# Linear attention on one core: who makes the low part of the transposed context rows

**Profile.** The page is one execution under the profiler, slowest core; times in us unless marked ns, Lnnn a source line. Parts: engine busy times, 40 slices in busy tenths (PEclk is TensorE's granted clock), DMA queues, the critical chain, the costliest instruction groups (busy, mean ns, idle before and its releaser), DMA issues. The chain is left out here.

```text
span 1525.0 us, 35403 instructions
## 1 busy us (share of the span) xinstructions
PE 1369.5 (90%) x11119; PEld 1214.6 (80%) x11119; DVE 1246.2 (82%) x2941; ACT 990.7 (65%) x2085; POOL 697.9 (46%) x952
## 2 busy tenths in 40 slices
PE   7899999999999999999529999999987799999994
PEld 6899999999999999999419999999984455555552
DVE  5888888888888888887789999999964677777774
ACT  5788888888888888887418777777743333333231
POOL 3355555555555555554534454444423334343321
PEclk9999999999999999999659999999997999999997
DMA  8678777777787777774155767677656799898960
GB/s 175 164 210 223 217 217 209 217 204 221 213 219 205 221 203 224 205 224 140 56 183 169 234 201 243 208 224 238 195 152 169 185 256 255 249 268 247 250 181 10
DMA packets 174679, 308.17 MB, mean 202 GB/s; under 512 B 13557, under 2 KB 123469, under 8 KB 174634
## 3 DMA queue, kind: packets, MB, share of 16 engines
q1 hardware_dynamic: 165369, 292.42, 67.2%
q0 software_dynamic: 3552, 9.70, 3.1%
q10 hardware_dynamic: 5712, 5.51, 1.0%
HBM read 250.96 MB, written 56.62 MB: 202 GB/s over the span
## 5 line engine op out<-in xcount | busy, mean ns | idle before, releaser
L273 POOL TENSOR_TENSOR ctx_lo<-ctx_first,ctx_hi 125x512 fp32r<-125x512 f32 x192 | 256.1, 1334 | 156.8 <-ACT ctx_hi L513 156.8
L55 PE MATMUL ps_k<-wk_hi,cT_hi 128*128 128x256 f32 x768 | 228.9, 298 | 19.8 <-DVE cT_lo L605 10.3
L629 DVE TENSOR_TENSOR fk_lo<-fk,fk_hi 125x512 fp32r<-125x512 f32 x192 | 184.1, 959 | 63.7 <-ACT fk_hi L521 60.9
L57 PE MATMUL ps_k<-wk_hi,cT_lo 128*128 128x256 f32 x768 | 215.0, 280 | 0.0
L56 PE MATMUL ps_k<-wk_lo,cT_hi 128*128 128x256 f32 x768 | 214.9, 280 | 0.0
L281 POOL TENSOR_TENSOR cT_lo<-cT_in,cT_hi 128x512 fp32r<-128x512 f32 x90 | 120.3, 1336 | 179.3 <-ACT cT_hi L496 179.3
L1172 POOL CAST wo_hi<-wo 128x256 fp32r<-128x256 f32 x231 | 110.8, 484 | 173.5 <-PE ps_h L57 173.5
L55 PEld LDWEIGHTS ps_k<-wk_hi,cT_hi 128*128 128x128 f32 x768 | 145.4, 189 | 34.0 <-issue 27.9
L521 ACT ACTIVATE fk_hi<-fk 125x512 fp32r<-125x512 f32 x192 | 120.6, 628 | 76.8 <-DVE fk L623 76.2
L1288 ACT ACTIVATE ex_h<-ps_h,bias 128x256 f32<-128x256 f32 x231 | 110.1, 477 | 74.1 <-PE ps_h L57 68.4
L57 PEld LDWEIGHTS ps_k<-wk_hi,cT_lo 128*128 128x128 f32 x768 | 145.7, 190 | 0.0
(11 more groups left out here) (328 smaller groups left out, 4279.5 us busy)
## 6 DMA issues: line engine op xcount, KB each, us to landing
ctxT<-squares SPq DMA_DIRECT2D x240, 192.0 KB, 3.2
cT_in<-ctxT SPq DMA_DIRECT2D x60, 768.0 KB, 4.6
ctx_first<-in_ctx SPq DMA_DIRECT2D x63, 672.0 KB
wi<-in_L_ffn_Wi SPq DMA_DIRECT2D x21, 1408.0 KB, 7.3
wo<-in_L_ffn_Wo SPq DMA_DIRECT2D x21, 1408.0 KB, 9.1
cT_back<-ctxT SPq DMA_DIRECT2D x30, 768.0 KB, 5.7
ctx_second<-in_ctx SPq DMA_DIRECT2D x24, 896.0 KB
c_ctx<-in_ctx SPq DMA_DIRECT2D x24, 896.0 KB
```

Of the source, the lines that this page charges most:

```text
L55: nc.tensor.matmul(out, lhs[0], rhs[0], start=start, stop=False)
L57: return nc.tensor.matmul(out, lhs[1], rhs[0], start=False, stop=stop)
L273: nc.gpsimd.tensor_tensor(mem["ctx_lo"][:, j % 3, :, 0:D], rows(j), mem["ctx_hi"][:, j % 3, :, 0:D], ALU.subtract).then_inc(clo_done, 1)
L629: nc.vector.tensor_tensor(fk_lo[:, j % 2], fk[:, j % 2], fk_hi[:, j % 2], ALU.subtract).then_inc(flo_done, 1)
```

**Old kernel.**

| what | value |
|---|---|
| time, median of 3 runs | 1528.15 us (1527.69 to 1529.79) |
| the profiled execution: time, span | 1526.79 us, 1525.0 us |
| TensorE, VectorE, ScalarE, GpSimd busy over the span | 90%, 82%, 65%, 46% |
| `cT_lo` on VectorE, from 100 to 700 us | 83 instructions, mean 942 ns |
| `fk_lo` on VectorE, from 100 to 700 us | 165 instructions, mean 964 ns |
| `cT_lo` on GpSimd, whole span | 90 instructions, 120.3 us |
| `ctx_lo` on GpSimd, whole span | 192 instructions, 256.1 us |
| granted TensorE clock, from 100 to 700 us | 1.00 |

**Computes.**

```python
def _feature_map(x):
    return jnp.where(x > 0, x + 1.0, jnp.exp(x))
q = query @ Wq.T
gate = jax.nn.sigmoid(query @ Wg.T + bg)
kvp = kv @ Wkv.T
k, v = jnp.split(kvp, 2, axis=-1)
...
q = _feature_map(q)        # per head
k = _feature_map(k)        # per head
kv_summary = jnp.einsum('bhsd,bhse->bhde', k, v)
k_sum = k.sum(axis=-2)
z = 1.0 / (jnp.einsum('bhld,bhd->bhl', q, k_sum)[..., None] + EPS)
attn = jnp.einsum('bhld,bhde->bhle', q, kv_summary) * z
out = attn * gate @ Wo.T
```

**Patch.**

`context_low` is taken out of GpSimd's list. VectorE makes `cT_lo` in each step, at the same place of its list as it did in every other one.

```diff
@@ GpSimd's list @@
-            def context_low(p, j):
-                p, j = p + j // JP, j % JP
-                pool.wait_ge(hi_done, p * JP + j + 1)
-                if isinstance(p, int) and p == 1 and j == 0:
-                    pool.wait_ge(lo_done[0], JP // 2)
-                nc.gpsimd.tensor_tensor(squared(cT_lo, j), turned_rows(j), squared(cT_hi, j), ALU.subtract).then_inc(lo_done[0], 1)
-
             def body(p, first, last):
                 for j in range(JP):
-                    if (j + AHEAD_T) % 2 == 0 and not (last and j + AHEAD_T >= JP) and not (first and j + AHEAD_T < JP):
-                        context_low(p, j + AHEAD_T)
                     if not (last and j + AHEAD_K >= JP):
                         row_low(p, j + AHEAD_K)
@@ VectorE's list @@
                         feature(p, j + 1)
-                    if by_hand(p, j + AHEAD_T) or (j + AHEAD_T) % 2 and not (last and j + AHEAD_T >= JP):
+                    if not (last and j + AHEAD_T >= JP):
                         context_low(p, j + AHEAD_T)
```

**Outcome.** Change in run time: +0.76%.

| | before | after |
|---|---|---|
| time, median | 1527.92 us (4 runs) | 1540.24 us (1538.01 to 1541.11, 4 runs) |
| ratio to before | | 1.0076, 95% interval 1.0059 to 1.0094 |
| the profiled execution: time, span | 1526.79 us, 1525.0 us | 1539.55 us, 1537.8 us |
| VectorE, GpSimd busy over the span | 1246.2 us, 697.9 us | 1311.0 us, 568.3 us |

A forecast was written before the change was run, and what follows sets the result against it. The prediction took TensorE to bound the stage, VectorE close behind. Added waits of 16 us less 8 us gave about +8 us, partly hidden, so +6 us in all: 1534 us, range 1518 to 1554 us.

The forecast's parts named there:

- What bounds the stage: Where the change acts, TensorE bounds the stage, busy 95.44 of 100 us, with VectorE close behind at 86.38.
- VectorE's added busy time: 90 moved subtractions add 85 us at 0.94 us each, less about 20 us; VectorE's busy share reaches about 95%.
- TensorE's waits: In 600 us, waits for VectorE's cT_lo and fk_lo (16.3 us) about double; the 7.6 us for GpSimd go.
- The step that failed: Waits of +16 - 8 in 600 us make about +8 us in the stage, part hidden: +6 us in all.
- The odd steps: VectorE's odd steps, already holding attention, gated, residual and norm, each get a subtraction ahead of fk_lo; waits (16.3 us) double.

**Why the prediction was right in direction and too small.**

**The main cause.** The change fills VectorE's in-order list, and it is full because its subtractions and small scalar products stand still beside those of GpSimd. VectorE's busy share went from 86 to 94 of 100 us, its results came later, and TensorE's waits for the low part of the transposed rows rose from 17.4 to 28.0 us in 600. With GpSimd's other subtraction (the plain rows) cut to a sixteenth of its columns, so that the changed kernel had next to no hold-up left, the change cost nothing: 1492.96 us with it, 1495.67 us without. With half of one subtraction of VectorE left out and GpSimd as it is, the changed kernel took 1518.85 us. So the load of the list makes the loss, and hold-ups are the part of it that has no use.

**Two large terms make the small sum.** With VectorE's 90 subtractions added and GpSimd kept as busy as before by a subtraction that nobody reads, the kernel took 1567.43 us, 2.5% above the 1529.45 us of the kernel before, some 38 us. Taking GpSimd's 90 away gave about 27 us of that back, of which some 4 us may be a clock that dipped in three pairs of that kernel. By the median pair, which leaves the dips out, each pair got 2.6 us longer by the one and 1.7 us shorter by the other. The 12 us of the change are the difference. It trades 0.69 us of unhindered VectorE time for 1.3 us of GpSimd time, and GpSimd's time was not free to VectorE.

**What bounds the stage.** The prediction said TensorE, with VectorE close behind. That is true of where the busy time lies, but the two are coupled more closely than it said: with GpSimd's plain-row subtraction cut, the kernel of before and the changed one gained 34 and 47 us, and TensorE reached 99.3 to 99.8 of 100 us. Most of its missing 4 us in 100 came from the hold-ups between VectorE and GpSimd already.

**VectorE's added busy time.** Forecast: 85 us less 20 us of relief, 65 us in sum, and a share of 95%, much of it in VectorE's gap before the features' low part. Measured: 1311.0 - 1246.2 = 64.8 us, and 94%. The gap did take much of it (63.7 us of idle time before, 19.8 after), but what is put there delays what stands behind it. That the sum was met is partly luck. The mean of the transposed rows' subtraction fell from 940 to 823 ns (180 x 0.117 = 21 us) and that of the features' low part from 959 to 934 ns (5 us), 26 us of relief where 20 were forecast. Most of it was given back in a place that I had not looked at: the 64 small scalar products of the summary now fall beside GpSimd's work and went from 14.8 to 33.5 us.

**All hold-ups together did not fall.** Against the durations of the changed kernel with GpSimd's plain-row subtraction cut (689, 686, 218, 350 and 397 ns), VectorE's two subtractions, the summary's scalars, the clipping of the query exponentials and the norm stood still (what the mean lies above those, times the count) for 51.8 + 22.9 + 3.5 + 14.4 + 4.6 = 97 us before, and 47.0 + 24.7 + 22.2 + 14.4 + 0 = 108 us after, although GpSimd worked 130 us less.

**TensorE's waits.** The forecast was that those for the transposed rows and the features' low part, 16.3 us, would double while GpSimd's 7.6 us go: +9 us in 600. The sum was near, +10.6 us, the split was not: the features' low part stayed at 6.5 us and the other rose from 9.8 to 28.0 us.

**The step that failed** is the last: "about +8 us in the whole stage, part of which is hidden: +6 us in all". Nothing was hidden. TensorE lost 10.8 us of work in the 600 us and the stage as a whole came out 11.9 us longer, of the 12.3 us measured. So the forecast took off 2 us where the runs took off none, and it sized the added waits at 8 us where they were 10.6 us in the 600 us and some 12 us in the whole stage.

**The odd steps.** I had put the loss down to the steps that also hold attention, gate, residual and norm. That was wrong. With GpSimd kept in three of those steps the kernel took 1534.66 us, and with GpSimd kept in the other three, so that VectorE took over in the heavy ones, 1535.92 us: about half of the loss each.

**Why the two engines hold each other up.** The Trainium skill, page "SBUF — State Buffer", section "Who interferes with whom", says that VectorE and GpSimd share a pair of SBUF ports, which only one of them holds at a time. It also says there that a VectorE instruction with two SBUF inputs contends with a GpSimd instruction that reads SBUF. By that rule, the traces agree on the subtractions: one that began at 306.14 us beside a GpSimd instruction ending at 307.06 ended at 307.60, 0.54 us after it. They agree on what is left alone as well: VectorE's instruction that reads one operand from PSUM (`fk`) took 655 ns before and after, 659 ns with GpSimd's plain-row subtraction cut, and never more than 692 ns.

**What to carry to other kernels.**

Before work is moved between VectorE and GpSimd, measure how long VectorE's instructions take when GpSimd is silent: the excess over that is load on VectorE that GpSimd makes, and the move changes it together with the load that it shifts. Where one engine bounds a stage to 96% and another is at 86%, ask whether the missing 4% are the second one's waits; a cut of the suspected disturber, which takes no instruction off the second, answers it in one run. Do not count on a part of the added waits being hidden when the waiting engine is the one that bounds the stage: here 10.6 us more of waits in 600 us made the stage 11.9 us longer.

**What the runs showed of the hardware that was not expected.**

- Fewer GpSimd instructions (282 to 192 in the stage) did not mean less hold-up of VectorE: 97 to 108 us. What counts is which instructions meet. With the same number of them on each engine, GpSimd kept in three steps of a pair gave means of 1051 ns for `fk_lo` and 698 ns for `cT_lo`, and GpSimd kept in the three others 822 and 1002 ns. That the same instructions meet in every pair, because each engine works its list in order, fits this but is argued.
- Very short instructions are held up as well: the 128x8 scalar products took 218 ns with GpSimd's work cut and up to 1064 ns in the changed kernel. A clipping of 128x256 elements with one SBUF input took 350 ns on average with GpSimd's work cut, and 1250 ns beside it.
- GpSimd pays too, when it comes second: in the changed kernel its 125x512 subtraction took 1.20 us when it came first, 1.59 us when it began at 318.20 with VectorE's `cT_lo` under way.
